# Heavy rows of a graph attention kernel in row layout, four strips of 32 columns, with ScalarE making diagonals, normalising and storing

## The chip, the cores and the metric

One Trainium2 chip, all eight cores. Core c works on rows c, c + 8, ... of the result, 1024 rows of 8192; nothing is exchanged between cores. The metric is device microseconds of the slowest core for one execution. Engines are named as in the profile: PE is TensorE (PEld its weight loads), DVE is VectorE, ACT is ScalarE, POOL is GpSimd, SP is SyncE.

## The reference

```
h = x @ W                                   # x: 8192 x 256, W: 256 x 256
s1 = h @ attn[:256];  s2 = h @ attn[256:]
e = leaky_relu(s1[:, None] + s2[None, :], 0.2)
e = where(adj > 0, e, -9e15)                # adj: 8192 x 8192 int32, 0 or 1
y = elu(softmax(e, axis=1) @ h)
out = layernorm(x + y)                      # eps 1e-5, no scale and shift
```

`adj` is sparse: an entry is 1 with probability 0.000244 w_i w_j, where w falls as the square root of the index. Most rows have a handful of ones, a few rows (the "heavy rows") have many.

## The kernel before, in words

A core has eight tiles of 128 rows. Its share of `adj` is 33.5 MB and comes as 32 quarters of 1 MB (four to a tile: 128 rows x 2048 columns), through a ring of five buffers (`ADJ_RING`) that SP requests in order: quarter q + 5 once quarter q is packed (`packed`, L326). Ahead of them SP requests W_T, attn, W and the eight chunks of x (L310 to L314). x stays whole in the on-chip memory (`X`, 64 blocks of 128 x 256).

All engines walk through the same steps `s`; step s has the pack of quarter s on PE. What a tile t needs is placed by lags: `tile_at(s, lag)` holds for s = 4(t + 1) + lag. So the order on each engine is fixed by hand, and an instruction waits for its semaphore with all that stands behind it on its engine.

The stages of a tile:

- `pack(q)` (PE, L365): four matmuls turn 16 blocks of columns into the bits of 512 words, sums of powers of two in PSUM (`pk`).
- `copy_words` (ACT) brings the words to `words`; `scan` (DVE, L580) takes the eight largest of each row, finds their places and exponents and from them the numbers of up to eight neighbours, `ids`. `note_heavy` marks rows with more neighbours than the tile's K (`KS`, 8 to 6).
- `gather` (POOL, L1071 on): one indirect DMA per neighbour slot brings 128 rows of x to `GATH`.
- `soft_logits` (DVE, L640): a dot product per slot (`dot`, L563) with `wa`, which is W times attn, then leaky relu and the largest. `soft_exp` (ACT).
- The weighted sum of the gathered rows: in most tiles POOL makes nine diagonal matrices (`spread_weights`, L1084 on) and PE multiplies with them (`aggregate`); in tiles 3, 4 and 5 (`DVE_TILES`) DVE adds the rows (`weigh`, L666) and PE turns the sum (`turn_agg`). One slot is the mean of x, for rows that have no neighbour: `add_to_mean` (PE), of which the last two chunks stand at steps 1 and 3 (`MEAN_AT`).
- `copy_agg` (ACT), `project` (PE: times W), `elu_parts` (ACT), `residual` (DVE: adds x, and mean and variance), `inverse_std` (POOL), `normalise` (DVE, L704), `store` (SP, L316).

The start on DVE is 72 dot products with rows of X: 64 blocks for `S2` (s2 of each node), eight for s1 of the core's own rows.

The heavy rows of the first two tiles (up to 32, `HR`) are worked out densely, spread over steps 8 to 41. `list_rows` (PE) picks their words, s1 and x with a one-hot matrix. In four groups: `unpack` (DVE) makes masks from words on 32 partitions, `turn_masks` (PE) turns them so that nodes lie on the 128 partitions, `mask` and `leak` (DVE) give the logits of 64 blocks x 32 rows in `Z`, `max_over_tiles` the largest; `turn_max`, `spread_max` (PE, at step 19, ahead of the pack of step 20) and `take_max` bring the row's largest to all partitions, `shift` (DVE) subtracts it, `dense_exp` (ACT), `add_weights` (DVE) sums, and `dense_sum` (PE, 16 parts) multiplies with X. `rounds` repeats this after the last tile for heavy rows that are left; in this run there are none.

## Time and profile before

| | |
|---|---|
| median of 3 runs | 210.15 us (209.09 to 211.57) |
| profiled execution | 209.97 us |
| its span, slowest core (core 2) | 208.2 us (cores 205.5 to 208.2) |
| mean granted clock of TensorE by core | 0.850 to 0.870 |
| bytes moved by the core's DMA queues | 45.76 MB |

The span is from the first to the last instruction of one core. The profile shows one execution; busy times are of instructions, and engines wait in the order of their programs. A tensor's buffer number is left out in its rows (`S2` stands as `S`, `D16` as `D`, `wide` and `misc` are PSUM banks). An f32 matmul stands as two MATMUL rows ("half-matmuls" below), so x128 there is 64 matmuls. The granted clock of PE has two levels, 1.2 and 2.4 GHz, written 0.5 and 1.0.

### The profile page before, as it was taken

Reading aid. Unit: us, or ns where it says so; the run is one execution under the profiler, and the core shown is the slowest. Engines: PE = TensorE matmul, PEld = TensorE weight load, DVE = VectorE, ACT = ScalarE, POOL = GpSimd, SP = SyncE. Lnnn points to the kernel's source line nnn. Section 1 sums busy time; section 2 is a strip of 40 time slices with the busy share of each in tenths; the row PEclk is TensorE's granted clock in tenths of the full one; section 3 lists DMA queues with packets and bytes.
Section 4 is the critical chain, followed back from the end, with each engine's and each line's share of the span. In section 5 each row is a group of like instructions: output and inputs, shape, how many; then the busy total and the mean of one; then the engine's idle time right before and its main releaser. Section 6 shows DMA issues by size and latency. Waiting matters only on the chain.

```text
span 208.2 us, 2484 instructions; the slowest of 8 cores (205.5 to 208.2 us)
## 1 busy us (share of the span) xinstructions
PE 151.0 (73%) x701; PEld 91.5 (44%) x701; DVE 134.4 (65%) x598; ACT 26.1 (13%) x81; POOL 92.0 (44%) x107
## 2 busy tenths in 40 slices
PE   0789995399734597999970199918987978999500
PEld 0478884177201133865840167303432434476400
DVE  0099998103207348959993799389689689895620
ACT  8000000001010001012002011201301021203200
POOL 8400000000576780688588227558347347423510
PEclk9999999769975569699996559996997999999965
DMA  5999999999999999999999419999710000000010
GB/s 104 241 305 365 307 337 323 318 338 332 338 299 327 310 333 329 329 323 335 333 309 325 163 24 317 312 303 339 233 47 15 25 19 15 25 0 25 20 47 3
DMA packets 10581, 45.76 MB, mean 220 GB/s; under 512 B 2933, under 2 KB 4756, under 8 KB 5568
## 3 DMA queue, kind: packets, MB, share of 16 engines
q1 hardware_dynamic: 7744, 43.52, 64.1%
q0 software_dynamic: 2816, 2.01, 4.3%
q8 instruction: 7, 0.11, 0.3%
q14 instruction: 14, 0.11, 0.2%
HBM read 50.07 MB, written 1.08 MB: 246 GB/s over the span
## 4 chain that ended last, share of the span: by engine, by line
DMA 24%; PE 22%; issue 16%; DVE 15%; POOL 15%; SPq 3%; ACT 1%; POOLq 1%; DVEq 0%; ACTq 0%
DMA ADJ<-adj 24%; POOL GATH L1081 11%; PE agg_ps L393 6%; PE pk L378 5%; PE wide L361 4%; SPq L314 2%; DVE places L595 2%; DVE agg L676 1%; POOL rstd L1103 1%; DVE Y L707 1%; PE h_ps L411 1%; PE wide L436 1%; PE maskT_ps L448 1%; PE misc L436 1%; DVE group_sums L830 1%
## 5 line engine op out<-in xcount | busy, mean ns | idle before, releaser
L1081 POOL DMA_INDIRECT GATH<-x,ids x58 | 65.5, 1129 | 19.7 <-issue 19.7
L378 PE MATMUL pk<-ADJ,D 128*128 128x512 fp8e4 x128 | 40.1, 450 | 14.6 <-DMA ADJ<-adj 14.6
L1069 POOL TENSOR_TENSOR pool_gate<-pool_zero 128x1 f32<-128x1 f32 x9 | 1.7, 192 | 72.6 <-DVE pens L616 72.6
L471 PE MATMUL wide<-X,Z 128*32 128x256 f32 x128 | 32.4, 405 | 0.0
L361 PE MATMUL wide<-X,nth 128*128 128x256 f32 x128 | 31.8, 413 | 0.6 <-DMA X<-x 0.6
L361 PEld LDWEIGHTS wide<-X,nth 128*128 128x128 f32 x128 | 26.9, 211 | 6.0 <-issue 1.6
L378 PEld LDWEIGHTS pk<-ADJ,D 128*128 128x128 bf16 x128 | 11.8, 106 | 35.7 <-DMA ADJ<-adj 15.6
L569 DVE CUSTOM_DVE_ANT_0 prod<-X,wa 128x256 f32<-128x256 f32 x72 | 25.1, 418 | 0.7 <-DMA X<-x 0.6
L569 DVE CUSTOM_DVE_ANT_0 prod<-GATH,wa 128x256 f32<-128x256 f32 x58 | 20.6, 416 | 3.5 <-DMA GATH<-x,ids 3.5
L471 PEld LDWEIGHTS wide<-X,Z 128*32 128x32 f32 x128 | 13.8, 115 | 16.0 <-issue 5.9
L393 PE MATMUL agg_ps<-diag,GATH 128*128 128x128 f32 x148 | 19.0, 283 | 0.0
L393 PEld LDWEIGHTS agg_ps<-diag,GATH 128*128 128x128 f32 x148 | 18.4, 202 | 0.0
L1093 POOL TENSOR_TENSOR diag<-ident,expd 128x1152 f32<-128x1152 f32 (+2 forms) x5 | 9.9, 1986 | 6.6 <-ACT expd L979 6.5
L967 ACT ACTIVATE words<-pk 128x512 f32<-128x512 f32 x8 | 4.7, 592 | 63.5 <-PE pk L378 60.1
L707 DVE TENSOR_SCALAR Y<-Y,mean_var,rstd 128x256 f32<-128x256 f32 x8 | 5.1, 634 | 9.7 <-POOL rstd L1103 9.7
L676 DVE SCALAR_TENSOR_TENSOR agg<-GATH,expd,agg 128x256 f32<-128x256 f32 x21 | 10.3, 491 | 0.7
L592 DVE MAX8 vals<-words 128x8 f32<-128x512 f32 x7 | 4.8, 687 | 8.9 <-issue 8.9
L986 ACT ACTIVATE aggT<-agg_ps 128x256 f32<-128x256 f32 x8 | 3.1, 384 | 51.7 <-PE agg_ps L393 28.2
L591 DVE MEMSET gate<- 128x1 f32 x8 | 0.5, 59 | 13.3 <-ACT words L967 13.3
L411 PE MATMUL h_ps<-W_sb,aggT 128*128 128x256 f32 x32 | 8.5, 388 | 0.5 <-ACT aggT L986 0.5
L350 PE MATMUL misc<-Z,a 128*128 128x256 f32 x8 | 3.8, 654 | 6.7 <-DMA W_sb<-W 6.7
L458 PE MATMUL misc<-ident,z_max 128*32 128x128 f32 x1 | 0.4, 395 | 10.0 <-DVE z_max L806 10.0
(141 smaller groups left out, 170.3 us busy)
## 6 DMA issues: line engine op xcount, KB each, us to landing
ADJ<-adj SPq DMA_DIRECT2D x31, 1024.0 KB, 14.1
X<-x SPq DMA_DIRECT2D x8, 1024.0 KB, 17.4
out<-Y SPq DMA_DIRECT2D x8, 128.0 KB, 3.2
ADJ<-adj SPq DMA_DIRECT2D x2, 512.0 KB, 4.5
GATH<-x,ids POOLq DMA_INDIRECT x58, 7.2
Z<-W_T SPq DMA_DIRECT2D x1, 256.0 KB, 2.9
W_sb<-W SPq DMA_DIRECT2D x1, 256.0 KB, 4.9
a<-attn SPq DMA_DIRECT2D x1, 2.0 KB, 3.2
```

The costliest lines, as they stand in the source:

```text
L361: done = nc.tensor.matmul(mean_ps[:, 0:D], nth[:], X[:, j, :], start=(j == 0), stop=(j == NX - 1))
L378: done = nc.tensor.matmul(pk[t % 2][:], D16[:, k, :], low_bytes[:, 4 * b * BW:4 * (b + 1) * BW:4], start=(k == 0), stop=(k == BLOCKS - 1))
L393: done = nc.tensor.matmul(agg_ps[:, c * P:(c + 1) * P], rows, diag[:, k, :], start=(k == 0), stop=(k == KS[t]))
L411: done = nc.tensor.matmul(h_ps[:, 0:D], aggT[:, t % 2, c * P:(c + 1) * P], W_sb[:, c, :], start=(c == 0), stop=(c == C - 1))
L471: done = nc.tensor.matmul(wide[0:HR, 0:D], Z[:, j, :], X[:, j, :], start=(j == 0), stop=(j == NX - 1))
L569: dve.tensor_tensor_reduce(prod[:, n % 2, :], rows, wa[:, a, :], 1.0, 0.0, ALU.mult, ALU.add, to)\
L592: dve.max(vals[:, 0:FOUND], from_words).then_inc(scan_steps, 1)
L676: dve.scalar_tensor_tensor(out=to, in0=GATH[:, r, k * D:(k + 1) * D], scalar=expd[:, b, k + 1:k + 2], in1=to, op0=ALU.mult, op1=ALU.add)\
L707: dve.tensor_scalar(y, y, mean_var[:, 0:1], rstd[:, 0:1], ALU.subtract, ALU.mult).then_inc(normed, 1)
L967: act.activation(words[:, t, :], pk[t % 2][:], ACT.Copy, accum_out=word_sum[:, t:t + 1])\
L1081: pool.indirect_dma_start(out=GATH[:, r, k * D:(k + 1) * D], out_offset=None, in_=x, in_offset=bass.IndirectOffsetOnAxis(ap=ids[:, r, k:k ...
L1093: pool.tensor_tensor(diag[:, 0:1 + KS[t], :], ident[:].unsqueeze(1).broadcast_to(shape), expd[:, b, 0:1 + KS[t]].unsqueeze(2).broadcast_to ...
```

## The change

The heavy rows move from a layout with nodes on the partitions to one with rows: partition 32 g + i holds row i and the quarter g of the nodes, 2048 "cells". For that s2 of every node is laid out along the rows once, at the start (`turn_s2`, `spread_s2`, `S2R`). Masks, `leak`, exponential and sum then work on 128 x 1024 twice, the largest comes with `mask` in one instruction, each partition subtracts its own largest inside the exponential, and the strips are folded together afterwards with the scale `cell_scale`. The probabilities are turned by PE (`turn_probs`), copied by ACT, and `dense_sum` writes four strips of 32 output partitions; the mean is summed in four strips as well, whole and ahead of the first pack.

ACT makes the diagonals (one ACTIVATE per slot) for all tiles; POOL's and DVE's ways of weighting go. ACT normalises and stores all tiles but the last. `scan` reads PSUM, and the copy of the words follows it. X is requested first on SP, and the three parameters are requested by ACT. Every gather slot has a semaphore of its own. The lags shrink, the last from 15 to 10.

```diff
-        LOGITS_LAG, EXP_LAG, WEIGH_LAG, TURN_LAG = 6, 7, 8, 9
-        INVERT_LAG, COPY_LAG, PROJECT_LAG, ELU_LAG = 8, 10, 11, 12
-        SUM_LAG, STD_LAG, NORM_LAG = 13, 14, 15
+        LOGITS_LAG, EXP_LAG, DIAG_LAG, AGG_LAG = 5, 6, 6, 7
+        INVERT_LAG, COPY_LAG, PROJECT_LAG, ELU_LAG = 7, 7, 8, 8
+        SUM_LAG, STD_LAG, NORM_LAG = 9, 9, 10
...
-        TURN_AT = [4, 6, 7, 9]
-        MASK_AT = [4, 7, 9, 10]
-        MAX_AT, SPREAD_MAX_AT = 11, 11
+        MASK_AT, OWN_AT, TOP_AT, LEAK_AT, DENSE_EXP_AT = 5, 6, 6, 7, 7
+        TURN_AT = [8, 9, 10, 11]
...
 # SP
-            sp.dma_start(W_T_sb, W_T.rearrange("(c p) d -> p c d", p=P)).then_inc(params_loaded, 16)
-            sp.dma_start(a12[:], attn).then_inc(params_loaded, 16)
-            sp.dma_start(W_sb[:], W.rearrange("(c p) d -> p c d", p=P)).then_inc(params_loaded, 16)
...
-                for t in range(T):
-                    if stored_after(t) == q:
-                        store(t)
...
 # PE
-                    done = nc.tensor.matmul(mean_ps[:, 0:D], nth[:], X[:, j, :], start=(j == 0), stop=(j == NX - 1))
+                    strip = slice(HR * (j % STRIPS), HR * (j % STRIPS + 1))
+                    done = nc.tensor.matmul(mean_ps[strip, 0:D], nth[:], X[:, j, :], start=(j < STRIPS),
+                                            stop=(j >= NX - STRIPS))
...
+            def turn_s2():
+                pe.wait_ge(dots, OWN_DOTS)
+                pe.wait_ge(ident_steps, 2)
+                nc.tensor.transpose(misc[0:NX, P:2 * P], S2[:], ident[:]).then_inc(s2_turned, 1)
...
+            def dense_sum(r, part):
+                pe.wait_ge(probs_copied, TURN_PARTS * r + part + 1)
+                for i in range(part * PER_PART, (part + 1) * PER_PART):
+                    for g in range(STRIPS):
+                        strip = slice(HR * g, HR * (g + 1))
+                        done = nc.tensor.matmul(wide[strip, 0:D], Z[:, i, strip], X[:, g * TURNS + i, :],
+                                                start=(i == 0), stop=(i == TURNS - 1))
...
 # DVE
+            def mask(r):
+                for h in range(2):
+                    half = slice(h * GW // 2, (h + 1) * GW // 2)
...
+                    dve.tensor_tensor_reduce(cells[:, half], S2R[:, half], masks[:, half], MASK_SCALE, NO_CELL,
+                                             ALU.subtract, ALU.max, cell_max[:, h:h + 1]).then_inc(masked, 1)
+            def leak(r):
+                for h in range(2):
+                    half = cells[:, h * GW // 2:(h + 1) * GW // 2]
+                    dve.wait_ge(own_added, 2 * r + h + 1)
...
 # ACT
+            def spread_weights(t):
+                act.wait_ge(exp_ready, t + 1)
+                if t >= 1:
+                    act.wait_ge(agg_ready, t)
+                for k in range(1 + KS[t]):
+                    act.activation(diag[:, k, :], ident[:], ACT.Copy, scale=expd[:, t % 2, k:k + 1])\
+                        .then_inc(diag_ready, 1)
...
+            def normalise(t):
+                y = Y[:, t % 2, :]
+                act.wait_ge(rstd_steps, RSTDS * (t + 1))
+                act.activation(y, y, ACT.Identity, bias=neg_mean[:, 0:1], scale=rstd[:, 0:1]).then_inc(normed, 1)
+                act.wait_ge(normed, t + 1)
+                act.dma_start(out_tiles[t], y).then_inc(out_stored[t % 2], 16)
...
+            def add_own(r):
+                for h in range(2):
+                    half = cells[:, h * GW // 2:(h + 1) * GW // 2]
+                    act.wait_ge(masked, 2 * r + h + 1)
+                    act.activation(half, half, ACT.Identity, bias=listed[:, 2:3]).then_inc(own_added, 1)
```

Two places of the order on the engines. First ACT, from the words of tile 1 to the exponentials of tile 2, before (`aggT` is `copy_agg`, `E` and `relu_h` are `elu_parts`, `expd` is `soft_exp`):

```order
L979 ACTIVATE expd,den<-logits,neg_max 128x9
L967 ACTIVATE words,word_sum<-pk 128x512
L986 ACTIVATE aggT<-agg_ps 128x256
L979 ACTIVATE expd,den<-logits,neg_max 128x9
L967 ACTIVATE words,word_sum<-pk 128x512
L994 ACTIVATE E<-h_ps,rden 128x256
L995 ACTIVATE relu_h<-h_ps,rden 128x256
```

And now, in the same place (`Y` is `normalise`, `out` the store, `cells<-cells,listed` is `add_own`, `cells,cell_den` is `dense_exp`):

```order
L931 ACTIVATE expd,den<-logits,neg_max 128x9
L939 ACTIVATE diag<-ident,expd 128x128 x9
L960 ACTIVATE Y<-Y,neg_mean,rstd 128x256
L962 DMA out<-Y 128x256
L982 ACTIVATE cells<-cells,listed 128x1024 x2
L946 ACTIVATE aggT<-agg_ps 128x256
L989 ACTIVATE cells,cell_den<-cells,neg_top 128x1024 x2
L922 ACTIVATE words,word_sum<-pk 128x512
```

The diagonals, the normalising of tile 0, its store and two passes over the cells have come between the exponentials of tile 1 and the copy of its sum.

Second PE at the start, before (`misc<-Z,a` makes `wa`, `wide<-X,nth` is the mean, `pk` the packs):

```order
L350 MATMUL misc<-Z,a 128x256 x4
L361 MATMUL wide<-X,nth 128x256 x48
L378 MATMUL pk<-ADJ,D 128x512 x8
L361 MATMUL wide<-X,nth 128x256 x8
L378 MATMUL pk<-ADJ,D 128x512 x8
L361 MATMUL wide<-X,nth 128x256 x8
L378 MATMUL pk<-ADJ,D 128x512 x20
```

And now (`wide<-E,ones` is `sum_mean`, `misc<-ident,S` is `turn_s2`, `turned<-S2T,cells` is `spread_s2`):

```order
L346 MATMUL misc<-Z,a 128x256 x4
L358 MATMUL wide<-X,nth 32x256 x64
L382 MATMUL pk<-ADJ,D 128x512 x8
L367 MATMUL wide<-E,ones 128x256
L426 MATMUL misc<-ident,S 64x128
L382 MATMUL pk<-ADJ,D 128x512 x4
L436 MATMUL turned<-S2T,cells 128x128 x16
L382 MATMUL pk<-ADJ,D 128x512 x28
```

The whole mean stands ahead of the first pack, and the sum, the turn and the spread of s2 stand between the packs of tile 0.

## Rows read from the trace of the kernel before

**Rows 1.** Page, parts 1 and 2: busy us by engine; DMA in 40 slices.

```profile
PE 151.0 (73%) x701; PEld 91.5 (44%) x701; DVE 134.4 (65%) x598; ACT 26.1 (13%) x81; POOL 92.0 (44%) x107
...
DMA  5999999999999999999999419999710000000010
GB/s 104 241 305 365 307 337 323 318 338 332 338 299 327 310 333 329 329 323 335 333 309 325 163 24 317 312 303 339 233 47 15 25 19 15 25 0 25 20 47 3
```

**Rows 2.** Page, part 4: the chain that ended last, by engine.

```profile
DMA 24%; PE 22%; issue 16%; DVE 15%; POOL 15%; SPq 3%; ACT 1%; POOLq 1%; DVEq 0%; ACTq 0%
```

**Rows 3.** Tile ADJ at 38, 107 and 147 us: one request each, landing after it.

```profile
L328 SPq DMA_DIRECT2D ADJ<-adj x1: 328/328/328, 38.1 to 38.1; - x1
...
DMA to landing us min/median/max: 15.1/15.1/15.1
...
L328 SPq DMA_DIRECT2D ADJ<-adj x1: 328/328/328, 107.2 to 107.2; - x1
...
DMA to landing us min/median/max: 11.8/11.8/11.8
...
L333 SPq DMA_DIRECT2D ADJ<-adj x1: 433/433/433, 146.7 to 146.7; - x1
...
DMA to landing us min/median/max: 4.0/4.5/5.1
```

**Rows 4.** Chain of waits in order of time, 104 to 118: start, us, what.

```profile
104.96 3.98 POOL GATH L1081
...
113.75 2.20 DVE Y L707
...
117.63 0.38 DVE z_max L806
```

**Rows 5.** Timeline from tile 7's scan to its logits: start, us, instruction.

```profile
165.36 0.69 DVE L592 MAX8 vals<-pk 128x8 f32<-128x512 f32 x1 [1.50 <-issue]
...
168.77 1.06 POOL L1081 DMA_INDIRECT GATH<-x,ids  x1 [0.53 <-issue]
...
175.60 0.99 POOL L1081 DMA_INDIRECT GATH<-x,ids  x1 [0.30 <-issue]
...
188.12 0.16 DVE L663 TENSOR_REDUCE neg_max<-logits 128x1 f32<-128x7 f32 x1
```

**Rows 6.** Line L1081, gathers: landing at 60 to 115, then at 150 to 180.

```profile
DMA to landing us min/median/max: 6.5/7.5/10.2
...
DMA to landing us min/median/max: 2.1/2.5/3.0
```

**Rows 7.** Groups: line, instruction, count | busy us, mean ns | idle before.

```profile
L569 DVE CUSTOM_DVE_ANT_0 prod<-X,wa 128x256 f32<-128x256 f32 x72 | 25.1, 418 | 0.7 <-DMA X<-x 0.6
...
L676 DVE SCALAR_TENSOR_TENSOR agg<-GATH,expd,agg 128x256 f32<-128x256 f32 x21 | 10.3, 491 | 0.7
...
L1011 ACT ACTIVATE D<-ident 128x128 bf16<-128x128 f32 x16 | 3.3, 294 | 0.0
...
L796 DVE SCALAR_TENSOR_TENSOR Z<-Z 128x512 f32<-128x512 f32 x4 | 2.7, 671 | 0.0
```

**Rows 8.** Timeline of the first 12 us: requests of X, PE's and DVE's first work.

```profile
2.27 5.13 SPq L314 DMA_DIRECT2D X<-x  x8
...
6.73 3.78 PE L350 MATMUL misc<-Z,a 128*128 128x256 f32 x8 [6.73 <-DMA W_sb<-W]
...
11.28 0.42 DVE L569 CUSTOM_DVE_ANT_0 prod<-X,wa 128x256 f32<-128x256 f32 x1
```

**Rows 9.** Whole chain of waits in order of time: start, us, what.

```profile
90.14 0.90 PE pk L378 x4
...
186.48 1.84 PE wide L471 x8
...
191.15 3.34 PE agg_ps L393 x28
...
199.49 0.41 DVE Y L707
```

More of the change, by code:

```diff
@@ L388, in aggregate @@
                     pe.wait_ge(agg_copied, t)
-                for c in range(C):
-                    for k in range(1 + KS[t]):
+                for k in range(1 + KS[t]):
+                    pe.wait_ge(diag_ready, slots(t) + k + 1)
+                    for c in range(C):
                         at = (k - 1) * D + c * P
@@ L427, in list_rows @@
             def list_rows(r, tiles):
                 pe.wait_ge(onehot_ready, r + 1)
-                for what, moving, to in (
-                    (None, lambda t: row_info[:, t, :], misc[0:HR, 0:3]),
-                    (None, lambda t: X[:, t, :], misc[0:HR, D:2 * D]),
-                    (None, lambda t: words[:, t, :], words_ps[0:HR, :]),
-                ):
-                    for t in range(tiles):
-                        nc.tensor.matmul(to, onehot[:, t, :], moving(t), start=(t == 0), stop=(t == tiles - 1))
@@ new lines, in list_rows, with turn_top @@
+                for t in range(tiles):
+                    nc.tensor.matmul(words_ps[:], onehot[:, t, :],
+                                     words[:, t, :], start=(t == 0), stop=(t == tiles - 1))
+                for t in range(tiles):
+                    done = nc.tensor.matmul(misc[0:HR, D:2 * D], onehot[:, t, 0:HR], X[:, t, :],
+                                            start=(t == 0), stop=(t == tiles - 1))
+                done.then_inc(listing, 1)
+            def turn_top(r):
+                pe.wait_ge(top_steps, TOPS * (r + 1))
+                nc.tensor.transpose(misc[0:1, P:2 * P], cell_top[:, 2:3], ident[:]).then_inc(top_turned, 1)
@@ new lines, in spread_top, with turn_probs @@
+            def spread_top(r):
+                pe.wait_ge(row_top_ready, 2 * (r + 1))
+                nc.tensor.matmul(misc[:, 4:5], row_tops[:].rearrange("o g i -> o (g i)"),
+                                 ones[0:1, 0:1], start=True, stop=True).then_inc(top_spread, 1)
+            def turn_probs(r, part):
+                n = TURN_PARTS * r + part
+                pe.wait_ge(probs_ready, 2 * r + part * 2 // TURN_PARTS + 1)
+                if n >= 2:
+                    pe.wait_ge(probs_copied, n - 1)
+                else:
+                    pe.wait_ge(s2r_ready, TURN_PARTS)
+                for i in range(PER_PART):
+                    first = (part * PER_PART + i) // U * U * P + (part * PER_PART + i) % U
+                    done = nc.tensor.transpose(turned[n % 2][:, i * P:(i + 1) * P],
+                                               cells[:, first:first + U * (P - 1) + 1:U], ident[:])
+                done.then_inc(probs_turned, 1)
@@ new lines, in copy_s2, with spread_s2 @@
+            def copy_s2():
+                act.wait_ge(s2_turned, 1)
+                act.activation(S2T[:], misc[0:NX, P:2 * P], ACT.Copy).then_inc(s2_copied, 1)
+            def spread_s2():
+                rows = S2R[:].rearrange("q (c p u) -> q c p u", c=SC, u=U)
+                for n in range(TURN_PARTS):
+                    act.wait_ge(s2_spread, n + 1)
+                    first = n * PER_PART
+                    act.activation(rows[:, first // U, :, first % U:first % U + PER_PART].rearrange("q p u -> q u p"),
+                                   turned[n % 2][:].rearrange("q (u p) -> q u p", p=P), ACT.Copy,
+                                   scale=1.0 / MASK_SCALE).then_inc(s2r_ready, 1)
@@ new lines, in add_own, with dense_exp @@
+            def add_own(r):
[3 more added lines that the diff above has]
+                    act.activation(half, half, ACT.Identity, bias=listed[:, 2:3]).then_inc(own_added, 1)
+            def dense_exp(r):
+                act.wait_ge(top_steps, TOPS * (r + 1))
+                for h in range(2):
+                    half = cells[:, h * GW // 2:(h + 1) * GW // 2]
+                    act.wait_ge(leaked, 2 * r + h + 1)
+                    act.activation(half, half, ACT.Exp, bias=neg_top[:, 0:1], accum_out=cell_den[:, h:h + 1])\
+                        .then_inc(probs_ready, 1)
```

623 lines of the change are left out of this document (292 added, 331 removed).

## The prediction

> **What bounds the kernel now.** The profiled execution took 209.97 us, of which its slowest core's span is 208.2 us, so 1.8 us lie around the span; the median of the runs shown is 210.15 us, 0.1% above, and I use the sum unscaled. I read the page's slices first. The DMA row stands at 9 almost without a break from the third slice to the 22nd, at some 325 GB/s: the stream of `adj` is the bound there [rows 1]. Then it drops for a slice and a half, and after slice 29 it is nearly empty, while the kernel runs on for a third of its time. The chain of waits says the same: DMA 24% of the span, then PE, DVE and POOL in equal parts [rows 2]. So three things can be won: the hole, the length of the tail, and the start.
>
> The rate first. The request for quarter 5 of `adj` (38.1) landed at 38.1 + 15.1 = 53.2, that of quarter 24 at 107.2 + 11.8 = 119.0 [rows 3]. That is 65.8 us for 19 quarters, 3.46 us each, 13.8 us for a tile of four. The last half quarter landed at 146.7 + 5.1 = 151.8 [rows 3]; at the undisturbed rate it would have been 119.0 + 7 x 3.46 = 143.2. The hole costs 8.6 us. Its cause is in the chain: one gather on POOL took 3.98 us in place of 1.00, `inverse_std` stood behind the gathers, DVE's `normalise` (L707) behind it, then the maximum of the heavy rows, and PE with all later packs behind that maximum [rows 4]. The slices of that stretch stand at 163 and 24 GB/s [rows 1].
>
> The tail: scan(7) starts at 165.36, 13.6 us after the last landing, since PE and DVE are behind. Its first gather starts at 168.77, the last at 175.60, but the logits of that tile end only at 188.12 + 0.16 [rows 5]. With a landing after 2.5 us on a quiet DMA [rows 6] they could have ended near 179.5: DVE was busy with `weigh`, `shift` and `add_weights`.
>
> **The change, part by part.**
>
> *Stores, normalise, strips.* SP no longer waits for `normed`; DVE loses seven of eight `normalise`, all of `weigh` (21 x 0.49 us, 10.3 [rows 7]) and the five passes of the heavy rows over 2,048 elements each. What it gets is four passes over 1,024: two `mask`, two `leak`. The nearest rows are 0.67 us for 512 elements (L796) and 0.35 us for the dot product's 256 (25.1 us for 72) [rows 7], so 1.2 to 1.4 us each, 5 us in all, where before five passes of four times 0.67 us or more took over 13. DVE falls from 134.4 busy us [rows 1] to about 105. None of this is on the path while the DMA stream is the bound; it is what takes DVE out of the tail.
>
> *Diagonals on ACT.* Nine ACTIVATEs of 128x128 per tile: 16 like them took 3.3 us [rows 7], so 0.2 us each and 1.9 us a tile, on an engine that is 13% busy [rows 1]. POOL loses 2 us on five tiles. Aggregation now starts when the first diagonal is there.
>
> *The mean and the start.* The mean's 128 half-matmuls stand ahead of the first pack, in four strips of 32 columns. X is requested at 0.80 in place of 2.27 [rows 8], so its stream starts 1.5 us earlier. More gathers will be in flight beside it (38 slots in place of 32 in the same stretch, 128 KB each at the same 325 GB/s, +2 us). I let the two cancel: last landing at 143.2, bounds 141.5 to 146.
>
> *The parameters.* They go through ACT's queue beside X. Before, alone, they were there at 6.73 and the dot products started at 11.28 [rows 8]. Now 32 rows of 1 KB on each of 16 engines compete with rows of 8 KB of X, 0.40 us each at 325 GB/s. A gather of eight such rows per engine landed after 7.5 us while the stream ran and 2.5 us without it [rows 6]: 5.0 us for eight rows, 0.63 each. So 13 to 20 us more: landing at 18 to 25 if that holds, 7 if it does not, and at worst only when all that SP has queued (13 MB, until 44 us) is through. I take 18. Dot products then run from 22.6 to 47.7 instead of 11.3 to 37. PE has a new wait at step 1: `turn_s2` needs every dot product, and packs 2 and 3 stand behind it and behind `spread_s2` (32 half-matmuls with two copies of ACT between, some 5 us). Tile 0 is packed near 55 rather than 46. DMA keeps working, since quarters 5 and 6 are requested before that wait.
>
> The Trainium skill ("DMA: Bandwidth & Descriptors", Queues, rings and completion order) has each DMA engine take turns between queue rows packet by packet. By it X's large rows slow the parameters, and the slower landing of the gathers under load agrees; without it they would land near 7, and the end would be 2 us earlier.
>
> *The lags.* They bring the last stages up by five steps, which matters only after the stream. What replaces the wait that made the hole: `normalise` now stands on ACT, again behind `inverse_std`, and that behind the whole gather of two tiles later; behind `normalise(0)` on ACT stands `add_own`, behind that DVE's `leak`, and behind it scan(3). So the chain POOL to heavy rows is back, but it delays a scan and no longer stops PE before the packs for long. Worked out with a gather of a tile as 0.7 + 8 x 1.37 us (5 steps in 6.83 us [rows 5]), 0.9 to 1.2 us for `inverse_std` and 7.5 us to land: scan(3) starts 7.5 us after its tile is packed (11 with late parameters). POOL then needs 11 to 13 us a tile against 13.8, and wins back 1 to 2.5 each. At step 26 DVE waits in `dense_normalise` for POOL's `dense_inverse_std`, which stands behind all of gather(5) and `inverse_std(3)`: scan(6) late by up to 7 us again. Through this gather(7) starts at 151.7 with early parameters and at 155.5 with late ones; with DMA as the only bound it would be 143.2 + 1.2 (last half pack, slow clock) + 3.4 = 147.9. I take 153.
>
> *The tail from gather(7)'s start.* Last gather +6.8, landed +2.5, dot and logits +1.4, exponentials and first diagonal +0.8, aggregation 3.34 us at the fast clock and about 6 at the slow one, to the end of Y 199.49 + 0.41 - 194.49 = 5.4 [rows 9], to the end of the span 208.2 - 199.9 = 8.3. Sum 28.6 fast, 32.0 slow; PE is now idle more in the tail, so 31. 153 + 31 = 184 for the span, **186 us** with the 1.8 around it.
>
> **The rivals.**
>
> *Strips run one after another.* The dense sum (L471, 128 half-matmuls of 32 columns) runs in one strip, one after another: 8 in 1.84 us, 0.23 each [rows 9], so 29.1 in all. Nothing shows two strips at once. Serial, each of steps 17 to 20 costs PE 0.9 (pack [rows 9]) + 7.3 (sum) + 0.5 (turn) = 8.7 us against 3.46, so PE falls 21 us behind and the ring of five quarters covers 17 less what it already lags: 8 to 11 us of hole, about 196 us. Side by side, 7.3 us in all and no hole. I lean to side by side, since the four write different partitions of one bank. The skill ("TensorEngine Tiling (Array Packing)", Tiling Modes) says that tiles of different columns load and multiply in parallel; its page "TensorE: Matmul & The Clock Gate" (Part 3) gives 2.38 times for three; by an estimate from that the sum takes 12 us and PE falls only 4 us behind.
>
> *All late scans are absorbed.* If the gathers land faster or ACT's wait comes out shorter, the end is the DMA's: 147.9 + 31 + 1.8 = 181 us. For it: POOL's slack. Against: the two waits above are in the order of the program.
>
> *Slower: the parameters starve.* If they land only when SP's queue is through, at 44, and the strips are serial, the mean runs from 48.5 to 77.6, quarter 5 is requested at 79, and the DMA is idle for 35 us: 186 + 28 to 30, about 215 us. It decides from a landing at about 41. Against it: the gathers do get through a full stream in 7.5 us.
>
> **Chances.** Forecast .61 (own range 181 to 192), serial strips .18 (190 to 203), DMA-bound .15, starved .04, the rest .02 for no change to speak of. The range that leaves out 2 in 10: 176 to 199. A measurement of this kernel tells about 1% from no change, so: faster by over 1% .94, within 1% .02, slower .04.
>
> **What would show it.** Right: no zero in the DMA row before 140 us; last half of `adj` landed near 143; first dot product near 22; DVE busy about 105 us; scan(3) well behind its pack, with `leak` waiting for ACT; gather(7) at 150 to 156. Wrong: a hole in the DMA row near steps 17 to 20 with L485 in steps of 0.23 us (serial strips); dot products at 11 (parameters not slowed); a first pack after 50 (starved).

## The result: slower, and the profile after

The changed kernel took 223.16 us (median of 10 runs, 221.1 to 236.1) against 211.36 us before; ratio 1.060, 95% interval 1.050 to 1.070: slower by 6%. The forecast was 186 us. The profiled execution took 224.91 us, its slowest core's span is 223.1. Ratios and intervals, here and below, leave out executions in a second, slower state, in which the cores of a die take some per cent longer whatever the kernel.

Spans by core and the medians of the two dies, which before were alike (205.5 to 208.2):

```profile
core 0: 209.8 us, clock 0.827
...
core 5: 223.1 us, clock 0.823
...
die 0 (median of its cores): 207.9 us, clock 0.821
die 1 (median of its cores): 217.1 us, clock 0.822
```

So two things went wrong: no core is faster than before, and one die loses 9 us more. The same die was the later one in all twelve executions whose cores are on record, by 7.2 to 13.8 us in the medians. First the page, parts 1, 2 and 4, of core 5, against [rows 1, 2]:

```profile
PE 122.9 (55%) x768; PEld 79.6 (36%) x768; DVE 105.2 (47%) x548; ACT 59.5 (27%) x166; POOL 85.3 (38%) x111
...
DMA  5989999996416999994599915620999920100010
GB/s 147 246 296 338 321 320 332 326 350 237 138 56 154 290 295 276 334 383 173 166 301 335 357 35 156 201 75 9 284 336 325 390 87 3 48 27 3 25 35 3
...
PE 25%; DVE 20%; DMA 18%; issue 13%; another core or an unknown queue 8%; POOL 7%; ACT 4%; ACTq 1%; POOLq 0%; DVEq 0%
```

DVE came down to 105.2 us as worked out, and it gained nothing: the stream of `adj` has three holes, at slices 10 to 13 (50 to 72 us), 19 and 20, and 24 to 28 (128 to 156). The first alone: (327 - 237) + (327 - 138) + (327 - 56) + (327 - 154) = 723, times 5.58 us a slice, over 327 GB/s, is 12.3 us of stream (an estimate that takes 327 GB/s as the undisturbed rate).

What made the first hole: PE's and DVE's timeline (start, us, instruction, idle before and what ended it).

```profile
26.00 3.78 PE L346 MATMUL misc<-Z,a 128*128 128x256 f32 x8 [26.00 <-DMA W_sb<-W]
...
55.87 0.42 PE L426 MATMUL misc<-ident,S 128*64 128x128 f32 x1 [10.19 <-DVE S L578]
56.08 1.91 PE L382 MATMUL pk<-ADJ,D 128*128 128x512 fp8e4 x4
57.92 7.19 PE L436 MATMUL turned<-S2T,cells 64*128 64x128 f32 x32
```

The parameters were there at 26.0 (23.1 to 26.0 on the cores), dot products ran to 55.8, and `turn_s2` (L426) waited 10.2 us for the last of them in front of pack 2. Then came pack 2, and 7.2 us of `spread_s2` in front of pack 3. `ADJ` requests and landing over these stretches:

```profile
L328 SPq DMA_DIRECT2D ADJ<-adj x3: 328/328/328, 40.9 to 58.0; - x3
...
L328 SPq DMA_DIRECT2D ADJ<-adj x8: 327/328/328, 67.0 to 85.4; - x8
...
L333 SPq DMA_DIRECT2D ADJ<-adj x1: 759/759/759, 168.4 to 168.4; - x1
```

Quarters 5, 6 and 7 were requested between 40.9 and 58.0 (the second of them at about 45), quarter 8 not before 67.0: for 22 us the stream got one new request. scan(0) started at 67.1, and the last request came at 168.4 in place of 146.7 [rows 3].

The second hole has a cause of its own. The new lag of the aggregate puts tile 1's in front of pack 12. It waits 3.8 us for its first diagonal, runs mostly at the slow clock (0.58 granted), and `list_rows` follows it, so that PE packs nothing from 90.0 to 104.0:

```profile
93.23 2.74 ACT L939 ACTIVATE diag<-ident,expd 128x128 f32<-128x128 f32 x9
93.78 1.19 PE L397 MATMUL agg_ps<-diag,mean_x 128*128 128x128 f32 x4 [3.77 <-issue]
94.76 6.12 PE L397 MATMUL agg_ps<-diag,GATH 128*128 128x128 f32 x32
...
103.96 1.07 PE L382 MATMUL pk<-ADJ,D 128*128 128x512 fp8e4 x4
```

SP's requests stand at 90.0 and then at 106.4, and slices 19 and 20, counted as above, are 5.4 us of stream. Core 0 has the same wait of 3.8 us at 93.0. No run moves this aggregate by itself, so what it costs in time is not shown.

The third hole is on one die alone. Timeline of PE and ACT on core 5, and then from its list of waits (us in all, times, longest) those that end by nothing the profile names (`remote`); core 0 has no such line:

```profile
125.53 1.93 PE L485 MATMUL wide<-X,Z 128*32 128x256 f32 x32
127.39 0.71 PE L475 MATMUL turned<-ident,cells 128*128 128x128 f32 x4
127.94 1.07 PE L382 MATMUL pk<-ADJ,D 128*128 128x512 fp8e4 x4
...
134.94 0.60 ACT L1000 ACTIVATE Z<-turned 128x512 f32<-128x512 f32 x1 [9.04 <-remote]
...
135.59 3.64 PE L485 MATMUL wide<-X,Z 128*32 128x256 f32 x32 [6.58 <-ACT Z L1000]
```

```profile
ACT Z L1000 <- remote: 13.9, 2, 9.0
ACT E L954 <- remote: 10.8, 2, 7.5
```

The second group of `turn_probs` stands as done at 127.39 + 0.71 = 128.1, and ACT, which waits for it alone, starts at 134.94: 6.8 us late. (Starts of matmuls are recorded, their ends modelled; the pack behind this group started at 127.94.) On core 0 the same copy starts within 0.1 us of its matmuls' end. The pack behind it is reported as late, since SP's next request follows at 135.0, and in the slices from 128 on the DMA moves 35, 156, 201, 75 and 9 GB/s. Before, ACT on cores 5 to 7 had waits of this kind too, of 3 to 10 us in all.

The tail, against [rows 5]: scan(7) at 183.7, then

```profile
189.42 1.10 POOL L1108 DMA_INDIRECT GATH<-x,ids  x1 [0.41 <-issue]
...
196.25 1.00 POOL L1108 DMA_INDIRECT GATH<-x,ids  x1 [0.27 <-issue]
```

and the end at 223.1: 33.7 us from the first gather, where 31 were forecast. Groups of the page that answer to [rows 7, 9]: diagonals, and the dense sum. At the fast clock 32 half-matmuls in four strips took 1.93 us, 0.06 each, where 8 in one strip had taken 1.84, 0.23 each:

```profile
L939 ACT ACTIVATE diag<-ident,expd 128x128 f32<-128x128 f32 x66 | 20.2, 388 | 0.3
...
L485 PE MATMUL wide<-X,Z 128*32 128x256 f32 x128 | 10.8, 445 | 9.4 <-ACT Z L1000 6.6
```

### The profile page after: what moved, and what is told of

It is laid out like the page before. It is cut to its first block, busy times and chain, and to the rows that moved or that the text cites. A ratio compares the mean times of both kernels' runs of the same rounds, so it can differ in the third digit from the quotient of the medians.

```text
span 223.1 us, 2716 instructions; the slowest of 8 cores (205.6 to 223.1 us)
## 1 busy us (share of the span) xinstructions
PE 122.9 (55%) x768; PEld 79.6 (36%) x768; DVE 105.2 (47%) x548; ACT 59.5 (27%) x166; POOL 85.3 (38%) x111
## 4 chain that ended last, share of the span: by engine, by line
PE 25%; DVE 20%; DMA 18%; issue 13%; another core or an unknown queue 8%; POOL 7%; ACT 4%; ACTq 1%; POOLq 0%; DVEq 0%
DMA W_sb<-W 11%; DVE prod L578 10%; PE agg_ps L397 9%; DMA ADJ<-adj 8%; PE pk L382 5%; POOL GATH L1108 4%; PE turned L436 3%; PE misc L346 2%; PE wide L485 2%; POOL rstd L1120 1%; DVE cells L796 1%; PE h_ps L406 1%; DVE places L603 1%; PE misc L452 1%
## 5 line engine op out<-in xcount | busy, mean ns | idle before, releaser
L1108 POOL DMA_INDIRECT GATH<-x,ids x58 | 60.8, 1049 | 17.8 <-issue 17.7
L397 PE MATMUL agg_ps<-diag,GATH 128*128 128x128 f32 x232 | 33.4, 313 | 0.0
L397 PEld LDWEIGHTS agg_ps<-diag,GATH 128*128 128x128 f32 x232 | 33.0, 230 | 0.0
L939 ACT ACTIVATE diag<-ident,expd 128x128 f32<-128x128 f32 x66 | 20.2, 388 | 0.3
L485 PE MATMUL wide<-X,Z 128*32 128x256 f32 x128 | 10.8, 445 | 9.4 <-ACT Z L1000 6.6
L397 PE MATMUL agg_ps<-diag,mean_x 128*128 128x128 f32 x32 | 6.4, 332 | 15.8 <-issue 8.0
L346 PEld LDWEIGHTS misc<-Z,a 128*128 128x128 f32 x8 | 2.5, 332 | 26.5 <-DMA W_sb<-W 26.0
L397 PEld LDWEIGHTS agg_ps<-diag,mean_x 128*128 128x128 f32 x32 | 5.3, 224 | 18.6 <-issue 18.1
L642 DVE TENSOR_TENSOR missed<-word_sum,found_sum 128x1 f32<-128x1 f32 x8 | 1.3, 159 | 18.4 <-ACT words L922 10.6
L485 PEld LDWEIGHTS wide<-X,Z 128*32 128x32 f32 x128 | 4.5, 124 | 14.4 <-ACT Z L1000 7.1
L600 DVE MAX8 vals<-pk 128x8 f32<-128x512 f32 x8 | 5.6, 694 | 6.9 <-issue 6.9
## 6 DMA issues: line engine op xcount, KB each, us to landing
Z<-W_T ACTq DMA_DIRECT2D x1, 256.0 KB, 12.8
W_sb<-W ACTq DMA_DIRECT2D x1, 256.0 KB, 24.1
```

The source lines that it names most:

```text
L346: done = nc.tensor.matmul(wa_ps[:, a * D:(a + 1) * D], a12[:, a * C + o:a * C + o + 1].broadcast_to([P, P]), W_T_sb[:, o, :], start=(o == ...
L397: done = nc.tensor.matmul(agg_ps[:, c * P:(c + 1) * P], rows, diag[:, k, :], start=(k == 0 and c == 0), stop=(k == KS[t] and c == C - 1))
L485: done = nc.tensor.matmul(wide[strip, 0:D], Z[:, i, strip], X[:, g * TURNS + i, :], start=(i == 0), stop=(i == TURNS - 1))
L600: dve.max(vals[:, 0:FOUND], from_words).then_inc(scan_steps, 1)
L939: act.activation(diag[:, k, :], ident[:], ACT.Copy, scale=expd[:, t % 2, k:k + 1])\
L1108: pool.indirect_dma_start(out=GATH[:, r, k * D:(k + 1) * D], out_offset=None, in_=x, in_offset=bass.IndirectOffsetOnAxis(ap=ids[:, r, k:k ...
```

## The experiments

Sixteen kernels, in five groups (e1 to e4, e5 to e8, e9 to e12, e13 and e14, e15 and e16), each group on another chip of the same kind. The kernel before, run beside each, stood at 210.9 to 212.2 us. The late die is the same for all kernels of one group: die 0, 1, 0, 0, 1 in this order, and die 1 in the result above. It goes with the chip, and not with the change alone: of the 55 executions of the kernel before in these groups, 47 had their slowest core on that same die. So I write "late" and "other" die, and give the medians of their cores' spans in the profiled execution; the time is that of the slowest core plus 1.7 or 1.8. Numbers of two groups are numbers of two chips, and I take differences of 1 us between them for none.

**One part undone or done alone.** e1: parameters on SP again.

```diff
+            sp.dma_start(W_T_sb, W_T.rearrange("(c p) d -> p c d", p=P)).then_inc(params_loaded, 16)
...
             for c in range(CHUNKS):
...
-            act.dma_start(W_T_sb, W_T.rearrange("(c p) d -> p c d", p=P)).then_inc(params_loaded, 16)
...
```

> The changed kernel with one part undone: SP requests W_T, attn and W ahead of X, as before the change. Theory A (the late parameters are the main loss, and they push everything behind them): they land near 7 us, dot products run from 11.5 to 37, turn_s2 no longer waits, scan(0) starts near 51 instead of 67, the second hole of the DMA row (50 to 72 us) goes, and the end comes 12 to 16 us earlier: 207 to 211 us. Theory B (the loss is made between steps 8 and 20, where POOL, ACT, DVE and PE wait for each other and PE of cores 4 to 7 finishes late): the early start is used up there, and the time is 217 to 222 us.

Measured 210.4 us. scan(0) at 48.6 to 54.7. A holds for the size; but the dies are far apart, late 204.7, other 194.6. The other die gained 13.3 us.

e2: the same move made in the kernel before.

> The kernel before with one part of the change alone: X first on SP, and ACT requests the three parameters. Theory A: they land at 23 to 26 us, PE's aggregate of X and all dot products come 16 to 18 us later, scan(0) comes near 63, and with no turn_s2 in PE's way most of it still arrives at the end: 220 to 228 us against 211. Theory B (such a delay is absorbed while the stream of adj is the bound, as scan(0) waits for nothing else then): 211 to 215 us.

Measured 219.4 us, ratio 1.043 (1.030 to 1.055). Between the two: half of the 17 us delay is absorbed there.

e3: strips one after another.

```diff
-                for i in range(part * PER_PART, (part + 1) * PER_PART):
-                    for g in range(STRIPS):
+                for g in range(STRIPS):
+                    for i in range(part * PER_PART, (part + 1) * PER_PART):
```

> The changed kernel, the same matmuls of dense_sum in another order: one strip of 32 columns after another within each part, not four in turn. Theory C (on cores 4 to 7 PE finishes up to 7 us late in this stretch because four strips run at once): the waits of ACT's Z copies marked remote vanish there, cores 4 to 7 come as near to cores 0 to 3 as before the change (within 3 us), and all pay the serial price of up to 5.3 us a part instead, near 212 to 222 us for all eight. Rival D (the lateness on cores 4 to 7 has another cause, as turn_probs or something outside PE): cores 4 to 7 stay 8 to 14 us behind cores 0 to 3 and the slowest is at 228 to 240 us.

Measured 226.95 us, ratio 1.083 (1.067 to 1.099). The group L485 takes 20.0 us on core 4 where it took 10.8: with the strips in turn they do overlap. But the remote waits stay (16.4 us at Z on core 1), so C falls. D has the cause right, that the lateness does not come of four strips at once, and both its numbers wrong: late die 220.6, other 215.5, 5 us apart and not 8 to 14, and 227 us where it had 228 to 240. At the fast clock 32 half-matmuls took 4.59 us one strip after another, 0.14 each, against 1.93.

e4: `S2_TURN_AT, S2_SPREAD_AT = 5, 6`, parameters still late.

> The changed kernel with turn_s2 and spread_s2 at steps 5 and 6 instead of 1 and 2, so that PE packs quarters 2 to 5 before it waits for the last dot product; the parameters stay late. Theory A (half of the late parameters' price is PE's wait at step 1 with 5 to 7 us of spread_s2 behind it, which stops the requests of adj): packs 2 to 5 run from 47 on, scan(0) starts at 56 right behind the dot products, the DMA row has no dip at 50 to 70, and the end comes 8 to 11 us earlier, 212 to 215 us. Theory B: 219 to 223 us, no difference.

Measured 213.5 us: A holds. PE of core 5, on the other die:

```profile
49.80 1.89 PE L382 MATMUL pk<-ADJ,D 128*128 128x512 fp8e4 x4 [1.25 <-DMA ADJ<-adj]
52.92 1.89 PE L382 MATMUL pk<-ADJ,D 128*128 128x512 fp8e4 x4 [1.22 <-DMA ADJ<-adj]
55.33 0.42 PE L426 MATMUL misc<-ident,S 128*64 128x128 f32 x1 [0.52 <-DVE S L578]
```

Packs now wait for the stream and not the stream for packs. And the two dies, e4's first:

```profile
die 0 (median of its cores): 207.8 us, clock 0.833
die 1 (median of its cores): 193.7 us, clock 0.840
```

The other die gains 14.2 us (207.9 to 193.7), the late one 9. On two cores of the late one the copy of agg(0) now has a remote wait, of 14.1 and 12.8 us.

**Both, and what holds the late die.** e5: e1's and e4's edits.

> The changed kernel with both edits that helped alone: parameters requested by SP ahead of X (alone 210.4 us), and turn_s2 and spread_s2 at steps 5 and 6 (alone 213.5 us). Theory A1 (both repair the same loss, the stop of the adj requests in the first 70 us): with early parameters turn_s2 waits for nothing at step 1 either, spread_s2 costs PE 5 to 7 us while the ring is full, and the two together are worth no more than the first alone: 207 to 211 us. Theory A2 (they add up, as spread_s2 at step 2 still holds up packs 3 and 4 in the first alone): 200 to 205 us.

Measured 217.0 us, ratio 1.018 (1.009 to 1.027): worse than either, and outside both theories. The other die is at 193.4, as with e4 alone (193.7) and e1 alone (194.6), so A1 is right there: the parameters' lateness costs 0.3 us once `turn_s2` does not stand in front of the packs. The late die went to 212.7. Core 7's waits:

```profile
ACT aggT L949 <- remote: 16.1, 1, 16.1
ACT Z L1003 <- remote: 15.6, 2, 9.1
ACT E L957 <- remote: 1.9, 1, 1.9
```

A wait of 16 us now stands behind agg(0), as on two cores in e4; it comes soon after `spread_s2`'s 32 half-matmuls.

e6: the dense sum's parts at every second step.

```diff
-        TURN_AT = [8, 9, 10, 11]
+        TURN_AT = [8, 10, 12, 14]
...
-        SUM_AT = [9, 10, 11, 12]
+        SUM_AT = [9, 11, 13, 15]
...
-        DENSE_ELU_AT, DENSE_NORM_AT = 17, 18
+        DENSE_ELU_AT, DENSE_NORM_AT = 20, 21
```

> As the run with both edits, and the four parts of turn_probs, copy_probs and dense_sum on every second step (8, 10, 12, 14) instead of four in a row, the rest of the heavy rows three steps later. Theory E (on the slower die PE reports its finished work up to 9 us late after stretches in which it issues many instructions): with the same instructions over twice the time the waits marked remote shrink from 14 to 20 us a core to under 7, the slower die comes within 5 us of the other, and the time falls 5 to 8 us below the run beside it. Rival F (the lateness hangs on something else, as an instruction's place in the program): the same sum of remote waits, and a time within 2 us of the run beside it.

Measured 217.1 us, no difference; the other die gained 4 (189.2), the late one 2 (210.8). The waits moved from Z to E (18.2 us on core 7). E in this form failed, and F's time came true.

e7: strips 1 to 3 do two of 16 products, so that the sums of the heavy rows lack the rest (44 half-matmuls is the right count of those left; the "36" of its text is a slip).

```diff
-                    for g in range(STRIPS):
+                    for g in range(STRIPS if i in (0, TURNS - 1) else 1):
```

> The changed kernel as it is (late parameters), with dense_sum cut: strips 1 to 3 do only the first and the last of their 16 products, so that the sums of the heavy rows are incomplete; 36 half-matmuls in all where the four strips had 128, hmm counted as halves 44 in place of 128. Theory E: the waits marked remote at ACT's Z copies (10 to 16 us on the slower die) go nearly whole, the slower die comes to within 4 us of the other, and the slowest core ends near 210 to 213 us. Rival F: they stay above 8 us, and the slowest core stays at 218 to 223 us, as the cut takes only some 5 us of PE work that nothing waits for.

Measured 213.0 us, ratio 1.005 (0.999 to 1.011). The waits at Z are gone, the dies stand at 207.2 and 209.5. Two cores keep 6 us at E, and all four of the late die 8 to 17 us in SP's waits for packs. So most of what made the late die late hangs on the dense sum. Columns that it streams, or number of instructions? e9 keeps the number, and leaves out of the same products all columns but one:

```diff
+                        cols = D if g == 0 or i in (0, TURNS - 1) else 1
-                        ... matmul(wide[strip, 0:D], Z[:, i, strip], X[:, g * TURNS + i, :],
+                        ... matmul(wide[strip, 0:cols], Z[:, i, strip], X[:, g * TURNS + i, 0:cols],
```

> The changed kernel with all 64 matmuls of dense_sum issued, but strips 1 to 3 over one column of X instead of 256 in their middle 14 products, so that the sums of the heavy rows are incomplete. The array does about a third of the work, as in the run with one strip (213.0 us), while the number of instructions is that of the changed kernel (223 us). Theory E1 (it is the number of PE's instructions that makes its reports late on one die): the remote waits at ACT's Z copies come back, 10 to 16 us on each core of that die, which ends 8 us or more behind the other; slowest core 216 to 222 us. Rival E2 (it is the work of the array, as power or its columns): remote waits under 6 us, dies within 4 us, 211 to 214 us.

Measured 222.7 us: with 42 of 64 matmuls shrunk to one column the time is that of the full kernel. Late die 217.6, other 206.4. Core 1's waits:

```profile
ACT Z L1001 <- remote: 14.1, 2, 9.2
ACT E L955 <- remote: 11.8, 2, 8.5
```

E1 holds against E2: with 84 of 128 half-matmuls on one column the lateness stays. At the fast clock a part of the dense sum takes PE 1.92 us here, 1.91 in e7 and 1.93 in the changed kernel, so PE's time is no rival either. What e7 left out and e9 kept are instructions: matmuls and the loads of their weights, which e9 does not tell apart.

**Smaller waits.** e8: `note_heavy` of tiles 2 to 7 two steps later (on e5).

> As the run with both edits, and note_heavy of tiles 2 to 7 two steps later on DVE. In the changed kernel it stands right behind scan(2) and waits 4 to 5 us for ACT's words, which now stand behind the copy of tile 0's sum; logits, lists and masks of the heavy rows are queued behind it. Theory G (this wait is on the path of steps 12 to 16): scan(3) comes 3 to 4 us earlier and the time falls 2 to 4 us. Rival H (the stream of adj is the bound until step 16, as the DMA row is at 9 there with early parameters): scan(3) moves by less than 1 us, the time by less than 1 us.

Measured 213.2 us, 3.8 less. The gain in time has the size that G gave, scan(3) moved by less: on core 0 scan(3) moved from 103.0 to 101.1, scan(4) from 114.4 to 111.6; the other die's median fell from 193.4 to 188.9.

e10: e1 with that edit.

> Parameters on SP as before the change, note_heavy of tiles 2 to 7 two steps later, and turn_s2 and spread_s2 back at steps 1 and 2, where the change has them. Theory E1: with the 32 half-matmuls of spread_s2 far ahead of agg(0), the 15 to 16 us remote wait at the copy of agg(0) goes (it was there in both runs with them at steps 5 and 6 on the slower die), the faster die stays at 189 to 193 us, the slower one comes to 198 to 206, and the time is 200 to 208 us. Rival F (the wait at agg(0) is tied to that instruction and not to what was issued ahead of it): it stays, and the time is 211 to 216 us.

Measured 209.1 us. The wait behind agg(0) is gone, as E1 has it (and as in e1, which has the spread at the same step); late die 201.9, other 191.4. The time is 1 us above the range, as Z kept 15.2 us on core 1.

e11: e10 with the parts at every third step.

> As the run beside it, with the four parts of the dense sum at every third step (8, 11, 14, 17), as thin as the kernel before had them. Theory E1 (a backlog of reports drains when PE's instructions stay under a rate, about 10 to 13 a us): remote waits after step 16 shrink below 5 us, the slower die comes within 6 us of the faster, 193 to 200 us. Rival: the backlog is only moved, as spreading over every second step did (E 18 us in place of Z 15), and the time is within 3 us of the run beside it.

Measured 210.9 us. Core 1's waits now:

```profile
ACT E L961 <- remote: 5.0, 1, 5.0
ACT Z L1007 <- remote: 1.4, 1, 1.4
...
SPq L331 <- remote: 29.0, 4, 11.7
SPq L334 <- remote: 4.1, 1, 4.1
```

ACT's waits shrank, from 24.8 us on core 1 to 6.4. But SP, which waits for PE's packs, still has 33.1 us of them (36.3 in e10). ACT, DVE and SP together have fewer on cores 1 and 3 (65 to 40 us, 40 to 21) and no fewer on cores 0 and 2 (22 to 23, 22 to 25), where the waits moved to SP. E1's 193 to 200 us missed, and the rival's time, within 3 us of e10, is the one that held. The other die went from 191.4 to 198.1, since the heavy rows then end in the tail, and the late one from 201.9 to 204.6. The rate of 10 to 13 instructions a us in the theory is not borne out by any run.

e12: e10 with ACT's `normalise` at `NORM_LAG + 2`.

> As the second run of this call, with ACT's normalise and store two steps later, so that add_own no longer stands behind normalise(0), and this behind POOL's inverse_std(0), which stands behind the gather of tile 2. Theory of the forecast (this chain holds leak and scan(3)): scan(3) comes 2 to 3 us earlier, every later gather with it, and the time falls 2 to 3 us. Rival H (gather(2) and logits(1) set add_own anyway, and the tiles after it are bound by the stream or by PE): under 1 us.

Measured 208.1 us, 1.0 less. scan(3) came 1.2 us earlier on the other die (mean of its cores 103.5 to 102.4) and 2.1 on the late one: the chain from POOL by `normalise` to `add_own` is there, but in the time it is worth less than the 2 to 3 us of the theory. The executions (205.3 to 219.9 us, against 208.8 to 211.6) scatter by more than the 1.0, and the other die's median did not fall (191.4, 192.8): no gain is shown.

**Fewer instructions for the same products.** e13: e12 with 16-bit operands in the dense sum and the mean, so that these 128 products are one MATMUL row each and not two (640 rows in all for 768).

```diff
-                        done = nc.tensor.matmul(wide[strip, 0:D], Z[:, i, strip], X[:, g * TURNS + i, :],
+                        done = nc.tensor.matmul(wide[strip, 0:D], Z16[:, i, strip], X[:, g * TURNS + i, :].bitcast(BF16)[:, 1::2],
```

> As the run with normalise later (208.1 us), and the 64 products of dense_sum and the 64 of the mean take 16-bit operands (ACT writes the probabilities as bf16, X and the constant are read as the upper half of their f32), so that each product is one MATMUL row and not two: some 128 of 768 rows fewer, 64 of them between steps 17 and 21. Theory E1 (the number of PE's instructions ahead decides how late they are reported on the slower die): remote waits there fall from 11 to 21 us a core to under 8, the slower die comes from 201 to 205 to 195 to 199 us, the faster stays at 189 to 194, and the time is 199 to 203 us. Rival (the lateness has a fixed place, the second group of turn_probs): waits as before, 206 to 209 us.

Measured 202.7 us (199.0 to 216.7) against 210.9: 4% faster than the kernel before, by the medians. Late die 194.7, other 187.3. The time is E1's, the waits are not: at Z core 1 went from 13.7 to 5.6 us and core 3 from 9.0 to 2.5, but all remote waits of ACT and DVE together are 7.7 to 23.7 us a core where E1 had under 8. And the other die, which has no such wait, gained 5.5 us of the late one's 8.7. The 16-bit operands do two things at once: they halve the rows, and they take PE's time for the dense sum from 10.1 to 2.8 us.

e14: e13 with the parts at every second step.

> As the run beside it, with the four parts of the dense sum on every second step. Theory E1: with half the instructions over twice the time the remote waits go, as at every third step (0 to 5 us), but the last stages of the heavy rows end three steps earlier than there, so that the tail keeps its length: slower die 192 to 196 us, time 195 to 199 us. Rival: as in the first attempt at spreading (217 against 217 us), no difference to the run beside it, within 2 us.

Measured 203.3 us (195.9 to 217.3): no difference, the rival holds, and spreading has failed a third time.

e16: the changed kernel with those operands alone.

> The changed kernel, parameters late and all orders as it has them, with 16-bit operands in dense_sum and mean alone: the same products with 128 MATMUL rows fewer. Theory E1: its slower die loses most of the 10 to 16 us of remote waits at the Z copies and ends within 6 us of the faster (205 to 209): 210 to 215 us. Rival (lateness at a fixed place of the program): 219 to 223 us.

Measured 213.0 us, ratio to before 1.000 (0.992 to 1.009): 10 us of the 223 go with 128 instructions and the 8 us of PE time for the dense sum that go with them (10.8 to 2.8). Its dies:

```profile
die 0 (median of its cores): 204.8 us, clock 0.798
die 1 (median of its cores): 207.8 us, clock 0.797
```

The late die gained 9.3 us, the other 3.1. The difference, 6.2 us, is the most that these medians put down to the lateness.

e15: e13 with the sum of the gathered rows in 16-bit operands too, 508 rows in all. The result is coarser in every row by this, which the kernel before is not.

```diff
-        diag = sb("diag", [P, SLOTS, P])
+        diag = sb("diag", [P, SLOTS, P], BF16)
+                        rows = rows.bitcast(BF16)[:, 1::2]
```

> As the run with 16-bit operands in dense_sum and mean (202.7 us), and the weighted sum of the gathered rows takes them too (diag is written as bf16, the rows and the mean are read as the upper half of their f32), which makes it coarser in all rows: 18 MATMUL rows a tile in place of 36, some 500 rows in all in place of 768. Theory E1: the remote waits of the slower die fall from 9 to 24 us a core to under 5, and it comes to within 3 us of the faster; the last aggregate takes 1.0 us instead of 3.4 (7 at the slow clock), so that the faster die ends at 183 to 187: 186 to 191 us. Rival: the waits stay above 8 us on two cores, 197 to 203 us.

Measured 193.7 us, ratio 0.920 (0.912 to 0.928), the fastest version here. Dies 184.0 and 184.9, but core 5 of the late one ended at 192.5, with waits that were to fall under 5 us:

```profile
ACT aggT L955 <- remote: 15.6, 4, 4.3
ACT Z L1009 <- remote: 5.7, 2, 3.2
```

E1 gave the direction and not the amount: the medians met, single cores did not, and both theories missed the time (186 to 191 and 197 to 203).

## Why the prediction was wrong

**The step that failed most** is the one on the parameters: "DMA keeps working, since quarters 5 and 6 are requested before that wait", with tile 0 packed near 55. The landing came at 23.1 to 26.0, where 18 was taken out of a range of 18 to 25; on core 5 that made every dot product 8 us later than in the sum. The new wait of PE at step 1 was named with what stands behind it. But with it stood packs 2 and 3, and each holds a request of SP: with `spread_s2` (7.2 us, taken as 5) quarter 8 was requested at 67.0, and 12.3 us of stream were lost. Priced were 2 us, measured on the other die are 14.2 (e4) or 13.3 (e1): either repair takes the whole loss. The late parameters by themselves cost what was said or less in this kernel: 0.3 us there (e5 against e4), which is no difference. In a kernel whose bound is a ring, a wait has to be priced by the requests behind the packs behind it, not by the pack of the first tile.

**What had no term at all** is the late die: 9 us in the medians, 13 on the slowest core (223.1 against core 0's 209.8). e16 gives back 10 us of the time, of which 3 went on the other die too. The views before showed its beginning, waits of 3 to 10 us named `remote` on three cores of one die; I read core 2 alone, and 67 MATMUL rows more with 32 of them in 2 us were priced by the array's time only.

**The lags** were to matter "only after the stream". In the second hole they mattered within it: the aggregate of tile 1 with its wait for ACT stands ahead of pack 12, some 5 us of stream by the estimate above.

**The chain of waits through the heavy rows.** scan(3) 11 us late with late parameters: it started at 121.1, and its last pack ended at 105.73 + 2.87 = 108.6, so 12.5. DVE waited for ACT's `add_own` as forecast (second line):

```profile
101.91 0.16 DVE L642 TENSOR_TENSOR missed<-word_sum,found_sum 128x1 f32<-128x1 f32 x1 [4.97 <-ACT words L922]
...
118.83 2.36 DVE L796 SCALAR_TENSOR_TENSOR cells<-cells 128x1024 f32<-128x1024 f32 x2 [2.21 <-ACT cells L982]
```

But the larger wait is the first line, which the forecast had not: `note_heavy(2)` for the words, which stand behind ACT's copy of agg(0). It, and not `normalise`, was worth moving (3.8 us in e8; in e12 nothing clear of the scatter).

**gather(7)** was forecast at 153; it started at 176.4 on core 0 and at 189.4 on core 5. e13, with early parameters, the smaller waits moved and 16-bit operands, has it at 152.75 on core 5 of its other die, whose span is 186.2.

**The tail** was taken as 31 us and measured 33.4 on core 0 and 33.7 on core 5, but not by the terms of the sum. They gave 28.6 with the last aggregate at the fast clock, and at the fast clock it ran, in 3.4 us on core 5. (With 6 us for it the terms give 31.3 and not the 32.0 that is written.) What the sum lacks is a wait on ACT: the logits of tile 7 are done at 201.5, and ACT starts its exponentials at 205.3, since the copy and the elu of tile 6 stand ahead, behind that tile's aggregate, mostly at the slow clock (0.57 granted):

```profile
197.39 5.56 PE L397 MATMUL agg_ps<-diag,GATH 128*128 128x128 f32 x28
...
201.36 0.16 DVE L667 TENSOR_REDUCE neg_max<-logits 128x1 f32<-128x7 f32 x1
202.99 0.38 ACT L946 ACTIVATE aggT<-agg_ps 128x256 f32<-128x256 f32 x1 [3.45 <-PE agg_ps L397]
...
205.32 0.30 ACT L931 ACTIVATE expd<-logits,neg_max 128x7 f32<-128x7 f32 x1
```

That is 3.8 us, and 1.5 more went to the last gather's landing (4.0 us from its start, 2.5 taken). On core 0 the wait is 3.4 us.

**The strips** overlap, as forecast: 10.8 us against 20.0 one after another. The rival of serial strips priced that at 10 us, from 0.23 a half-matmul; made so in e3, at 0.14 each, it cost 7.6 on the other die (215.5 against 207.9). By the rule of the Trainium skill ("TensorEngine Tiling (Array Packing)", Tiling Modes) they would, and the trace agrees.

**The diagonals** take 0.30 us each from start to start (nine in 2.74), not 0.2: 0.85 us a tile that lay beside other work. **DVE** at 105 was met (105.2), though the terms that the forecast names lead from 134.4 only to about 113, so part of that is luck. The chain's parts of PE, DVE and POOL [rows 2], called equal there, are 22, 15 and 15%; nothing in the sum rests on it. **The rival on the slow side** had the right mechanism, parameters that starve and requests that stop, but with a landing at 41 as the point from which it decides; a wait in front of pack 2 made it decide at 26.

Counted up, by medians of the other die: the changed kernel 207.9, with `turn_s2` and `spread_s2` later and early parameters 193.4 (e5), with the smaller waits moved and 128 instructions fewer 187.3 (e13). With 1.8 around the span that last is 189.1, 3.1 above the forecast. So 186 + 3.1 + 6.1 (e13) + 14.5 (e5) + 9.2 (late die) + 6.0 (its slowest core) = 224.9 us, the profiled execution. The sum comes out because its terms are differences of one row of numbers; what each stands for is less sure, as they come from several chips. The 14.5 come from one place of the order (e1, e4). The 6.1 mix order and 16-bit operands: e8 moved that die by 4.5 against e5, e13 by 5.5 against e12. The last two are the late die, of which e16 gave back up to 6.2 in the medians.

## What to carry to other kernels

Where a stream through a ring is the bound, list for each new wait the packs behind it and the requests that each of these frees, and put work that waits for the last of a long row of operations behind as many packs as the ring has buffers (here that gained 14 us on one die, and on the late one brought a new wait at the copy of agg(0), so it has to be measured where it lands). Read the spans and the waits of all cores, both dies, and not only the slowest: the same PE time with 84 small half-matmuls more made the late die 8 us later here (e9 against e7). Two fixes that gained 13 and 10 us alone gained 6 together (e1, e4, e5), while the other die gained 13 to 15 in all three: measure the pair, and by die.

## What the runs showed of the hardware

PE's finished work is reported late on one of the two dies in stretches with many PE instructions, 6.8 us in the place followed above, with waits of up to 16 us in e5; the matmuls themselves stand in the trace with their usual times. It falls with the number of instructions: 44 for 128 half-matmuls takes it away at Z (e7), one column for 256 does not (e9). 16-bit operands that halve the rows take most of it at Z (3.0 to 3.8 us in e16, where it was 10.6 to 15.7) and less of it in all (e13). That it hangs on their rate is not shown: the same count spread by two steps (e6, e14) moved the waits from one copy of ACT to another, and spread by three (e11) they fell on two cores of four and moved to SP's requests on the others. With 508 rows core 5 still had 29 us of such waits in all (e15), so a law for it is not shown. Every execution here had its instructions recorded; whether the lateness is in the chip's way of reporting or comes with the record stays open, as does why it is one die on one chip and the other on the next.

Three requests of 256, 2 and 256 KB on ACT's queue beside a full stream landed 12.8, 17.0 and 24.1 us after they were issued; ahead of it they were all there at 6.73 [rows 8]. That agrees with the Trainium skill ("DMA: Bandwidth & Descriptors", Queues, rings and completion order) as the prediction used it.
